# Merged row transfers, and the norms of a feed-forward layer from a quadratic form of its input instead of from its output

**Trace summary.** One profiled execution on the slowest core, in us unless ns is written; L12 is line 12 of the kernel. 1 busy time (PEld: TensorE's weight loads), 2 busy tenths in 40 slices (PEclk: granted clock), 3 DMA queues, 4 the chain that ended last, 5 costly groups with the idle time before them and its releaser, 6 DMA issues.

```text
span 526.1 us, 11995 instructions
## 1 busy us (share of the span) xinstructions
PE 305.3 (58%) x4141; PEld 208.5 (40%) x4141; DVE 345.1 (66%) x991; ACT 257.9 (49%) x575; POOL 165.5 (31%) x141
## 2 busy tenths in 40 slices
PE   5289999944046656469999917500000599999000
PEld 4145455522023434346777717300000267787000
DVE  0023758898998786854665524979889316687786
ACT  1022222220226777769999905824063168776251
POOL 1000264363444456430000003524035204553352
PEclk9995655556567887857999966855555599999555
DMA  3341620000000101111222323000000000000005
GB/s 101 81 115 48 162 69 16 1 1 1 1 23 18 29 23 27 40 35 40 73 71 68 76 58 101 19 1 1 0 0 0 1 0 2 0 0 1 0 9 151
DMA packets 35615, 19.24 MB, mean 37 GB/s; under 512 B 4114, under 2 KB 34739, under 8 KB 35571
## 3 DMA queue, kind: packets, MB, share of 16 engines
q1 hardware_dynamic: 35570, 18.65, 13.6%
HBM read 11.98 MB, written 6.65 MB: 35 GB/s over the span
## 4 chain that ended last, share of the span: by engine, by line
issue 30%; PE 30%; DVE 15%; POOL 8%; DMA 6%; SPq 6%; ACT 4%; DVEq 0%; ACTq 0%; POOLq 0%
PE ps L1552 5%; PE ps L1492 4%; DMA Vb<-v_scratch 4%; PE ps L1339 4%; PE ps L1560 3%; PE ps L1328 2%; PE ps L1502 2%; PE ps L1319 2%; SPq L450 2%; PE ps L1423 2%; PE ps L1348 1%; PE ps L1479 1%; PE ps L1408 1%; PE ps L1306 1%; POOL QK L677 1%
## 5 line engine op out<-in xcount | busy, mean ns | idle before, releaser
L1408 PE MATMUL ps<-ident,UP 128*128 128x128 f32 x64 | 13.0, 340 | 101.2 <-issue 74.1
L719 ACT ACTIVATE hsT<-ps 128x32 f32<-128x32 f32 x128 | 25.3, 198 | 86.8 <-PE ps L1339 86.8
L791 ACT ACTIVATE Pb<-ps 128x1024 f32<-128x1024 f32 x64 | 61.9, 1021 | 4.5 <-PE ps L1479 4.2
L1408 PEld LDWEIGHTS ps<-ident,UP 128*128 128x128 f32 x64 | 9.0, 171 | 106.8 <-issue 83.8
L1339 PE MATMUL ps<-hsT,wh_sb 128*32 128x32 f32 x1016 | 44.1, 249 | 5.7 <-ACT hsT L719 4.7
L656 POOL TENSOR_TENSOR QK<-QK,ada 128x512 f32 (+1 forms) x8 | 12.2, 1527 | 100.2 <-DVE QK L1158 100.2
L1431 PE MATMUL ps<-wqkv_sb,uT 128*128 128x384 f32 x64 | 30.6, 616 | 22.4 <-ACT uT L733 22.4
L1339 PEld LDWEIGHTS ps<-hsT,wh_sb 128*32 128x32 f32 x1016 | 27.2, 139 | 38.6 <-ACT hsT L719 37.5
L1492 PE MATMUL ps<-Pb,Vb 128*32 128x128 f32 x1024 | 36.3, 285 | 2.8 <-DMA Vb<-v_scratch 2.1
L1085 DVE COPY x_st<-ps 128x512 f32<-128x512 f32 x32 | 22.1, 692 | 21.4 <-PE ps L1492 21.4
L1552 PE MATMUL ps<-uT,w_sb 128*128 128x512 f32 x64 | 33.1, 646 | 1.5 <-ACT uT L733 1.5
(11 more groups left out here) (190 smaller groups left out, 833.5 us busy)
## 6 DMA issues: line engine op xcount, KB each, us to landing
v_scratch<-Vaug SPq DMA_DIRECT2D x32, 72.0 KB, 2.0
Vb<-v_scratch SPq DMA_DIRECT2D x32, 72.0 KB, 1.9
x_st<-in_x_dram SPq DMA_DIRECT2D x32, 64.0 KB, 2.0
X<-in_x_dram SPq DMA_DIRECT2D x32, 64.0 KB, 2.6
o_scratch<-ob SPq DMA_DIRECT2D x32, 64.0 KB, 1.6
QK<-o_scratch SPq DMA_DIRECT2D x32, 64.0 KB, 2.3
out_dram<-X SPq DMA_DIRECT2D x8, 256.0 KB, 3.2
ada<-ada_scratch SPq DMA_DIRECT2D x4, 384.0 KB, 5.4
```

The source lines that it names most:

```text
L719: A.activation(hsT[par][:, s * N:(s + 1) * N], ps[:, par, s * N:(s + 1) * N], ACT.Tanh).then_inc(h_ready, 1)
L791: A.activation(Pb[par][:, 2 * hf:2 * hf + 2, :, :].rearrange("p g j q -> p (g j q)"), ps[:, bank:bank + 2, :].rearrange("p g c -> p (g c)" ...
L1408: ins = turn(ps[:, bank, k * P:(k + 1) * P], UP[par][:, k, :], ident[:, :])
```

**Timings so far.**

- median of 3 runs: 524.75 us (524.37 to 524.87)
- profiled execution, its own time: 527.87 us
- span in the profile: 526.1 us
- granted TensorE clock, mean over the span: 0.728
- TensorE matmuls busy: 305.3 us, 58% of the span
- TensorE weight loads busy: 208.5 us, 40%
- VectorE busy: 345.1 us, 66%
- ScalarE busy: 257.9 us, 49%
- GpSimd busy: 165.5 us, 31%

**Computes.**

```python
def _L0_cond_ref(x, h0, Wx, Wh, b):
    xW = jnp.einsum('ntd,dh->nth', x, Wx) + b
    def step(prev_h, xw_t):
        next_h = jnp.tanh(prev_h @ Wh + xw_t)
        return (next_h, next_h)
    ...
def logmap0(x):
    n = _norm(x)
    return jnp.arctanh(jnp.clip(n, EPS, MAX_TANH_ARG)) * x / n
def expmap0(v):
    n = _norm(v)
    return jnp.tanh(n) * v / n
def plin(x, w, b):
    return expmap0(logmap0(x) @ w + b)
...
    attn_out = plin(_from_heads(out_h), w_o, b_o)
    ...
    xm = expmap0(xn * (1 + sc_mlp) + sh_mlp)
    ff = plin(plin(xm, w_f1, b_f1), w_f2, b_f2)
    ff_t = g_mlp * logmap0(ff)
    return mobius_add(residual, expmap0(ff_t))
...
x = x + _L0_cond_ref(x, cond_1024, ...)
x = x + _L1_cond_ref(x, cond_1024[:, None, :], ...)
```

**Patch.** Four things are changed together. First, the transfers of x rows, of values and of the attention output are made one for each group instead of four (group_rows). Second, the bias of the recurrent layer goes into PSUM by a product over 128 rows, of which all but the first of one operand are zero, instead of over one row, and the bias is loaded to all partitions for it. Third, ahead of the output product TensorE transposes w_f1 and makes the 128 by 128 matrix w_f1 w_f1^T (W1G), the vector 2 w_f1 b_f1 (W1B) and the number b_f1 . b_f1 (B1S). Fourth, in the feed-forward stage the squared norm of v is worked out as u . (W1G u + W1B) + B1S: a product of 512 columns on TensorE and one operation on VectorE for each group, before the same column of ones; the squares on ScalarE and the sums of chunks on VectorE are gone. The factor of group j + 1 is now made while f2 of group j runs, and squared_norms stands behind f1 instead of behind f2. Left out of the diff are the declarations of semaphores and the new counts in waits.

```diff
@@ -132,8 +132,8 @@
         wada_sb = sb("wada_sb", [P, 6 * D])
         w1_sb = sb("w1_sb", [P, FF])
         w2_sb = sb("w2_sb", [P, FF // P, D])
-        b_row = sb("b_row", [1, D])
-        ones_row = sb("ones_row", [1, P])
+        b_rows = sb("b_rows", [P, D])
+        first_row = sb("first_row", [P, P])
         cond_sb = sb("cond_sb", [N, D])
         h0T = sb("h0T", [P, N])
         ident = sb("ident", [P, P])
@@ -218,6 +218,11 @@
         vT = [Pb[i][:, :, :, :].rearrange("p g j q -> p (g j q)") for i in range(2)]
         RV = sb("RV", [P, 6, TILES])
 
+
+        W1G, W1B, B1S = sb("W1G", [P, D]), sb("W1B", [P, 1]), sb("B1S", [P, 1])
+        w1T = SQT[:, :, :, :].rearrange("p a k d -> p (a k d)")[:, 0:FF]
+        ZU = [vsq[i][:, 0:GW] for i in range(2)]
+
         ps = ctx.enter_context(nc.psum_tensor("ps", [P, 8, 512], F32))
 
 
...
@@ -340,6 +349,11 @@
 
             v = ap.rearrange("n (g k s) d -> s n g k d", g=GROUPS, s=TS)
             return v[s, :, bass.ds(j, 1), :, :].rearrange("n o k d -> n (o k) d")
+
+        def group_rows(ap, j):
+
+            v = ap.rearrange("(m k) (g s) d -> g s m k d", k=TILES, g=GROUPS)
+            return v[bass.ds(j, 1), :, :, :, :].rearrange("o s m k d -> (o s) m k d")
 
         def batch_rows(ap, j, k):
 
@@ -446,14 +460,13 @@
                     sp.dma_start(x_st[par][s * N:(s + 1) * N, :, :], step_rows(x, j, s)).then_inc(xs_in[par], 16)
 
             def load_x(j, par):
-                for k in range(TILES):
-                    sp.dma_start(tiles(cols(X1, j, GW))[:, k, :], batch_rows(x, j, k)).then_inc(x_in[par], 16)
+                sp.dma_start(cols(X1, j, GW), group_rows(x, j)).then_inc(x_in[par], 16)
 
             load_steps(0, 0)
             sp.dma_start(wx_sb[:, :], Wx).then_inc(rnn_w, 16)
             sp.dma_start(cond_sb[:, :], cond).then_inc(rnn_w, 16)
             sp.dma_start(wh_sb[:, :], Wh).then_inc(rnn_w, 16)
-            sp.dma_start(b_row[:, :], b.unsqueeze(0)).then_inc(rnn_w, 16)
+            sp.dma_start(b_rows[:, :], b.unsqueeze(0).broadcast_to([P, D])).then_inc(rnn_w, 16)
             load_steps(1, 1)
             sp.dma_start(wada_sb[:, :], w_ada).then_inc(all_w, 16)
             sp.dma_start(bada[:, :], b_ada.unsqueeze(0).broadcast_to([N, 6 * D])).then_inc(all_w, 16)
...
@@ -486,19 +499,17 @@
 
                     sp.wait_ge(xT_ps, 2 * i + u - 1)
                     load_steps(2 * i + u, u)
-                    sp.wait_ge(x_in[u], 64 * i)
+                    sp.wait_ge(x_in[u], 16 * i)
                     load_x(2 * i + u, u)
 
             def store_v(j, par):
                 sp.wait_ge(v_ready, j + 1)
-                for k in range(TILES):
-                    sp.dma_start(batch_rows(v_dram, j, k),
-                                 Vaug[:, k, :, :].rearrange("p h c -> p (h c)")).then_inc(v_out, 16)
+                sp.dma_start(group_rows(v_dram, j), Vaug[:, :, :, :].rearrange("p k h c -> p (k h c)")).then_inc(v_out, 16)
 
             by_pairs(sp, store_v)
 
 
-            sp.wait_ge(v_out, 64 * GROUPS)
+            sp.wait_ge(v_out, 16 * GROUPS)
 
             def load_v(n, par):
                 sp.dma_start(Vb[par][:, 0:H * VW], v_dram[bass.ds(n, 1), :, :].rearrange("o t c -> (o t) c")).then_inc(v_in[par], 16)
@@ -530,10 +541,8 @@
             def load_o(i, par):
 
                 sp.wait_ge(oT_ps, nn(2 * i - 2))
-                for at in range(2 * TILES):
-                    j, k = 2 * i + at // TILES, at % TILES
-                    sp.dma_start(o_ld[par][:, at * D:(at + 1) * D],
-                                 batch_rows(o_dram, j, k)).then_inc(o_in[par], 16)
+                for u in range(2):
+                    sp.dma_start(o_ld[par][:, u * GW:(u + 1) * GW], group_rows(o_dram, 2 * i + u)).then_inc(o_in[par], 16)
 
             for i in range(GROUPS // 2):
                 load_o(i, i % 2)
@@ -549,7 +558,9 @@
         def _(pool):
             G = nc.gpsimd
             G.memset(ident[:, :], 0.0).then_inc(pool_chain, 1)
-            G.memset(ones_row[:, :], 1.0).then_inc(pool_const, 1)
+            G.memset(first_row[:, :], 0.0).then_inc(pool_first, 1)
+            pool.wait_ge(pool_first, 1)
+            G.memset(first_row[0:1, :], 1.0).then_inc(pool_const, 1)
             G.memset(Vaug[:, :, :, :], 1.0).then_inc(pool_const, 1)
             G.memset(ones[:, :], 1.0).then_inc(pool_chain, 1)
             for i in range(2):
...
@@ -852,14 +863,7 @@
 
                 act.wait_ge(f1_ps, CHUNKS * j + c + 1)
                 act.wait_ge(f2_ps, nn(TILES * (j - 1)))
-                act.wait_ge(vsq_done, nn(CHUNKS * (j - 1)))
                 A.activation(vT[par][:, c * GW:(c + 1) * GW], ps[:, 1 + c, :], ACT.Identity, bias=b1[:, c:c + 1]).then_inc(vT_copied, 1)
-
-            def square_v(j, par, c):
-                act.wait_ge(vT_copied, CHUNKS * j + c + 1)
-
-                act.wait_ge(ss_ps, nn(j - 1))
-                A.activation(vsq[par][:, c * GW:(c + 1) * GW], vT[par][:, c * GW:(c + 1) * GW], ACT.Square).then_inc(vsq_done, 1)
 
             def root_v(j):
 
@@ -868,12 +872,11 @@
 
             def hidden(j, par, last=0):
 
-                for c in range(CHUNKS):
-                    square_v(j, par, c)
-                    if last < 2:
+                if last < 2:
+                    for c in range(CHUNKS - 1):
                         copy_vT(j + 1, 1 - par, c)
-                    if c == 0 and not (isinstance(j, int) and j == 0):
-                        root_v(j - 1)
+                    root_v(j + 1)
+                    copy_vT(j + 1, 1 - par, CHUNKS - 1)
                 if not last:
                     copy_uT(j + 2, par, 0, uT_ps3, f1_ps, CHUNKS * (j + 1), uT_copied3)
                 if not (isinstance(j, int) and j == 0):
@@ -882,6 +885,7 @@
             copy_uT(0, 0, 0, uT_ps3, f1_ps, 0, uT_copied3)
             for c in range(CHUNKS):
                 copy_vT(0, 0, c)
+            root_v(0)
             copy_uT(1, 1, 0, uT_ps3, f1_ps, 0, uT_copied3)
             hidden(0, 0)
             hidden(1, 1)
@@ -890,7 +894,6 @@
                     hidden(2 * i + u, u)
             hidden(GROUPS - 2, 0, last=1)
             hidden(GROUPS - 1, 1, last=2)
-            root_v(GROUPS - 1)
             squares(GROUPS - 1, 1, p2_done, sqp2_ready, ga2_ready, sqg2_ready, r32_done)
             tanh(2)
             act.wait_ge(ab2_ready, 1)
...
@@ -1168,6 +1171,13 @@
                 dve.wait_ge(sqg_ready, j + 1)
                 V.reduce_sum(R3[:, 1:3, bass.ds(TILES * j, TILES)], SQ3[par][:, 1:3, :, :], AX.X).then_inc(r3_done, 1)
 
+            dve.wait_ge(w1T_ps, 1)
+            V.tensor_copy(w1T, ps[:, 6, :]).then_inc(w1T_copied, 1)
+            dve.wait_ge(gram_ps, 1)
+            V.tensor_copy(W1G[:, :], ps[:, 7, 0:D]).then_inc(gram_copied, 1)
+            V.tensor_scalar(W1B[:, :], ps[:, 7, D:D + 1], 2.0, None, ALU.mult).then_inc(gram_copied, 1)
+            V.tensor_copy(B1S[:, :], ps[:, 7, D + 1:D + 2]).then_inc(gram_copied, 1)
+
             by_pairs(dve, after_attention)
             sum1(GROUPS - 1, 1)
             dve.wait_ge(r3_done, GROUPS)
@@ -1222,14 +1232,11 @@
             dve.wait_ge(uss_done3, GROUPS // 2)
             clip_factors(bass.ds(0, NT), NT, small, ru_ready3)
 
-            def add_chunks(j, par, hf):
-
-                dve.wait_ge(vsq_done, CHUNKS * j + 2 * hf + 2)
-                at = [vsq[par][:, c * GW:(c + 1) * GW] for c in range(CHUNKS)]
-                V.tensor_tensor(at[2 * hf], at[2 * hf], at[2 * hf + 1], ALU.add).then_inc(sum_half, 1)
-                if hf:
-                    dve.wait_ge(sum_half, 2 * j + 2)
-                    V.tensor_tensor(at[0], at[0], at[2], ALU.add).then_inc(sum_done, 1)
+            def quadratic(j, par):
+
+                dve.wait_ge(z_ps, j + 1)
+                dve.wait_ge(ss_ps, nn(j - 1))
+                V.scalar_tensor_tensor(ZU[par], ps[:, 5, :], W1B[:, 0:1], uT[par][:, :], ALU.add, ALU.mult).then_inc(zu_done, 1)
 
             rvc = Chain(dve, chain_rv)
 
@@ -1237,38 +1244,47 @@
 
                 dve.wait_ge(rv_sqrt, j)
                 dve.wait_ge(ss_ps, j + 1)
-                V.tensor_scalar(RV[:, 0, :], ps[:, 5, 0:TILES], EPS2, None, ALU.max).then_inc(rv_max, 1)
-
-            def second(j, par):
+                V.tensor_scalar(RV[:, 0, :], ps[:, 5, 0:TILES], B1S[:, 0:1], EPS2, ALU.add, ALU.max).then_inc(rv_max, 1)
+
+            def factor_v(j, par):
 
                 rvc.start(j)
                 dve.wait_ge(rv_sqrt, j + 1)
                 rvc.link(V.tensor_scalar(RV[:, 2, :], RV[:, 1, :], 1.0 / CLIP, 1.0, ALU.mult, ALU.max))
-                rvc.link(V.reciprocal(RV[:, 4, :], RV[:, 2, :]))
+                rvc.link(V.reciprocal(RV[:, 4 + par, :], RV[:, 2, :]))
+
+            def second(j, par):
+
                 dve.wait_ge(f2_ps, TILES * (j + 1))
                 for k in range(TILES):
-                    ins = V.scalar_tensor_tensor(PA[par][:, k, :], ps[:, 6 + par, k * D:(k + 1) * D], RV[:, 4, k:k + 1], b2[:, :],
```

(94 more changed lines are left out.)

**Predicted.** The prediction took TensorE to bound the feed-forward stage. Its terms, +5 there, -6 at the start, -1 at the values' joint and 0 after attention, summed to -2 us: 522.5 us, 80% range 517.0 to 529.0.

**After the run.** Change in run time: +0.71%.

| | before | changed |
|---|---|---|
| median | 524.87 us (524.37 to 527.45, 7 runs) | 529.05 us (527.00 to 530.73, 7 runs) |
| ratio | | 1.0071, 95% interval 1.0044 to 1.0098 |
| profiled execution, span | 526.1 us | 528.2 us |
| granted TensorE clock | 0.728 | 0.727 |
| VectorE, ScalarE busy | 345.1, 257.9 us | 332.0, 244.1 us |

The kernel became slower by 4.2 us by the medians.

What follows compares the result with a forecast made beforehand.

Steps and rivals of the forecast that it cites:

- The pace of the feed-forward stage: Feed-forward stage: TensorE stays the limit, before at 8.34 us a group without a gap; the new product adds 7.1 us.
- The size of that stage: Feed-forward stage: it grows by about 5 us in all.
- the last factors do not lag f2 any more: End of the feed-forward stage: the last factors no longer lag f2, put at 3 us saved.
- The matrix ahead of the output product: Joint after attention: the 24 small passes for W1G, W1B and B1S cost about 3 us.
- The forecast for the loads: Joint after attention: eight issues become two before the first transposes, 3.9 us saved, less 0.6 for landing.
- they cancel: Joint after attention: the saving from fewer issues and the cost of the 24 passes cancel, 0 us in the sum.
- the start: Start of the kernel: eight issues become two ahead of the weights, 4 us and up to 8; 6 us taken off.
- the joint of the values: Joint of the values: the change gives 1 us.
- The way to the other side: Transfers: issue time grows with rows, merging saves almost nothing, longer TensorE work and matrix remain, about 530 us; slower had 0.30.

**Why the prediction was wrong.**

The prediction said 522.5 us, 2 us faster; measured were 529.05 us against 524.87, a ratio of 1.0071 (1.0044 to 1.0098). The main cause is the quadratic form: the two parts that belong to it, put alone into the kernel before, made it slower by a ratio of 1.0221 (1.0177 to 1.0265), 11.6 us, while the merged transfers and the new bias product alone made it faster by a ratio of 0.9808 (0.9757 to 0.9858), 10.1 us. In the changed kernel's traces its price is 4.3 us for a loop of waits that the new order closed, 2.7 for the longer work on TensorE and 5.0 for the matrix made ahead of the output product. The prediction had 8 us for the quadratic form and 10.3 for the rest. The forecast missed by 6 us: 3.6 of them are the quadratic form, and about 2 are what the two halves lose when they stand together.

1. **The pace of the feed-forward stage.** The prediction took it that TensorE, the limit before at 8.34 us a group without a gap, stays the limit, with one more product; this step failed. The product did cost 0.86 us a group, but the changed kernel ran at 9.74 us a group where its TensorE work is 9.20. The new order had closed a loop: ScalarE squares the group before only after the copy of the new transposes; VectorE's sums wait for those squares; and second and the next quadratic form stand behind the sums in VectorE's program, with TensorE's norms behind them. Moving the same sums one group later in VectorE's order brought the groups to 9.20 us and the kernel to 523.7 us, 5.3 us less by the medians and 4.5 by the ratios to the kernel before; cutting the new product to a quarter of its columns, which leaves the loop as it was, changed nothing that can be measured (528.8 us). So the loop, not TensorE's own work, set the pace of that stage. The kernel's text shows it without a run: which operation stands ahead of the first link of the next group, on each engine, and what it waits for.

2. **The size of that stage.** Forecast were +5 us; between the two writes of BE, the last coefficients of the two mobius additions, the trace has 153.3 us before and 160.3 after, +7.0. With the sums moved, so without the loop, it is 156.0, +2.7, less than forecast. There f2, from its first to its last product, spans 63.1 us instead of 60.0, its start comes 3.4 us later in the stage, and the end behind f2 is 3.8 us shorter. The mechanism at the end was right: the last factors do not lag f2 any more, and forecast were 3 us for it.

3. **The matrix ahead of the output product.** It was put at 3 us, against 3.3 us that the merged loads save there. The mechanism was right and the size too small: the 24 passes took 5.0 us, 0.21 us each, where the estimate comes to 0.125. TensorE came to them out of a wait of 5.7 us for the load, and the granted clock over them was 0.50, the 1.2 GHz level. With the matrix moved behind the output product, where TensorE has nothing to do, the same 24 passes took 2.9 us at a granted clock of 1.00, the kernel took 524.3 us, 4.7 us less by the medians and 3.8 by the ratios, and the joint, from the last exponential of attention to the first write of BE, was as long as without any matrix (46.5 us, against 46.4). The forecast for the loads was near: the joint shrank from 50.8 to 46.6 us with the transfers merged alone, 4.2 us. With both it took 51.4 us, 0.6 more than before, near the forecast that they cancel, since both terms were too small.

4. **The merged transfers and the bias.** The prediction gave the merged transfers 6 us at the start, where SyncE issues transfers while TensorE and ScalarE are nearly idle, 1 us at the joint of the values and 3.3 at the joint after attention. The sum of 10.3 us came out, by luck. The transfers alone gave 5.5 us (518.8 us against 524.3). The joint after attention makes 4.2 of these, so by subtraction about 1.3 us are left for the start and the values together, where 7 were forecast; this step failed too. In that run the first loads of x took 1.38 us of issue instead of 8.67, but the old loads had one long issue of 3.46 us among them, and the transfers next in line now took 4.67 us instead of 2.01. The recurrence came out of its longest wait at 24.8 us, against 29.2 and 27.2 in two executions with the old loads; its last step started at 107.5 us, against 114.0 and 109.8; and at the last exponential of attention the lead over the nearer of the two was 1.4 us (296.4 against 297.8). With such a spread the share of the start can't be told more closely, and why so little of it lasts stays open. The other 4.5 us came from the recurrent bias over 128 rows, to which the prediction gave nothing: a step of the recurrence that has a bias product takes 0.65 us instead of 0.84, and there are 32 such steps.

5. **The way to the other side** that the prediction named, about 530 us because issue time grows with the rows of a transfer, met the measured time by luck: issue time did not grow (0.69 us each for the two x loads of 256 KB, 0.66 for 64 KB). What grew is the landing, from 2.6 to 5.0 us for a load of x rows, which the prediction had put at 0.6 more. The Trainium skill, in "DMA: Bandwidth & Descriptors", section "Anatomy of one DMA — SWDGE (gpsimd) path", gives about 2.0 us fixed and the bytes at 436 GB/s for transfers issued by GpSimd; an estimate from that section is 0.45 us more for 192 KB more. On SyncE's queue, which that section does not cover, the trace shows 2.4 us more, and the measurement decides here.

The two halves of the change together are 2.2 us slower than the sum of their ratios. This lies within the intervals, but the joint after attention shows one place of it: there the matrix cost 2.6 us while the loads still came tile by tile (53.4 us against 50.8), and 5.0 us behind merged loads (51.4 against 46.4). In the kernel before, TensorE waits another 1.20 us for a load after the output product of the first group, and the eight passes of the next group take 1.91 us; with the matrix alone that wait is gone and those passes take 1.06 us, so that the output product, from its first to its last pass, spans 18.9 us instead of 21.3. With merged loads and no matrix it took 19.2 us already, so there was less to win back, and with both it took 19.9. That is read from the traces; no run tests it.

**What to carry to other kernels.**

Work taken off engines that are not the limit did not pay here, and when the order of the program is changed for it, trace one group around all engines: a sum that waits for squares, placed ahead of the first link of the next group, cost 4.5 to 5.3 us and was cured by moving it one group later. Put work that is made once where its engine idles: the same matrix cost 3.8 to 4.7 us at a joint and nothing that can be measured behind it. When a change has several parts, price each one from a row, the small ones too; the bias product that looked like a detail was worth as much as either of these. And time the parts by themselves: the fastest kernel of all is the one without the quadratic form, 514.3 us; no run puts the two cures together.

**What was not expected of the hardware.**

- A product over one row cost more than one over 128 rows between other products. Its passes are as long (416 ns against 421 in the median), but they started 0.26 us after those of the recurrent product instead of 0.13, and the step took 0.84 us instead of 0.65, at the same granted clock of 0.50. The Trainium skill, in "TensorE: Matmul & The Clock Gate", section "Why this matters for your kernels", says that a single product over 32 rows takes the time of one over 128. The trace agrees for one row and the pass by itself, and the step shows what that sentence leaves out. That one row is the reason is not shown: in the run with the bias over 128 rows, transposes of 128 by 128 that follow the recurrent product in other steps start 0.27 us after it too (54.87 to 55.14 us), so it may be any change of shape between passes.
- With the narrower product one group of the feed-forward stage ran partly at the lower clock level, a mean granted clock of 0.86 over 12 us, and lost 1.66 us, while the changed kernel had 1.00 over the same 12 us with the full product. TensorE had 10.88 us of busy time there instead of 11.49. That the lighter load was the cause is not shown: it is one execution of each.
